# Two top-2 mixtures with eight experts: regions fixed per expert, slots by running rank, and nine whole tiles taken out of the first token half

## What was changed

- Every expert gets a fixed region of `slots_dram`, 2048 slots from `2048 * expert`. A token's slot is then its rank so far plus a constant, so slots are made four tiles (a group of 512 tokens) at a time, from running counts; layer norm statistics, turning, logits and routing go by such parts too. Row transfers of a group are issued once that group has its slots.
- After half of the tokens are routed, nine tiles that are already whole (all 128 slots taken, whichever expert has them) are listed, read when the first 16 row transfers have landed, and worked off ahead of the other 30. Which tile lies where is now a number in `tile_at`, so each tile is read with a transfer of its own (39 in place of 4).
- `b2` and `b1` lie beside `W1` and `W2` in one array, and the copy of a tile's weights (now 128x1156) brings them along; the table of biases per tile and the b2 product over all tokens go.
- The mixture's weights for the tokens are computed after the tile loop. In the closing additions ScalarE scales half of the returned rows.
- Both `slots_dram` (now 1 + 128 * 135 slots of 132 words each) are filled during a0. In f1 the subtracting part of the split of a1's weights goes from VectorE, ahead of the loop, to GpSimd, between its transfers of the loop. Fewer warming products (8 for 18), more output buffers (10 for 6).

```diff
-    GROUPS = ((0, 2), (2, 8), (8, 22), (22, PASSES))
-    WARM = 18
+    FIRST = -(-(K * TOKENS // 2 - E1 * (SLOTS - 1)) // SLOTS)          # 9
+    YBUF = 10
+    GROUPS = ((0, 1), (1, 2), (2, 4), (4, FIRST), (FIRST, FIRST + 1), (FIRST + 1, FIRST + 3), (FIRST + 3, FIRST + 6),
+              (FIRST + 6, FIRST + 12), (FIRST + 12, FIRST + 20), (FIRST + 20, PASSES))
+    EARLY, WARM = 14, 8
     def sync(sp):
-        sp.dma_start(slots_dram[:, :].rearrange("(p r) n -> p r n", p=P),
-                     empty[:, :].unsqueeze(1).to_broadcast([P, per, ROW])).then_inc(emptied, 16)
-        sp.dma_start(b1[:, :, :], w["b1"]).then_inc(w_loaded, 16)
-        sp.dma_start(b2[:, :], w["b2"]).then_inc(w_loaded, 16)
+        fr.load(sp)
         for e in range(E1):
             ...
+        sp.dma_start(w_all[:, :, B2:B1], w["b2"].unsqueeze(0).to_broadcast([P, E1, P])).then_inc(w_loaded, 16)
+        sp.dma_start(w_all[:, :, B1:ALL], w["b1"]).then_inc(w_loaded, 16)
         if early:
             early.sync(sp)
-        wait_sent(sp, rows_sent, 16 * (K * TILES - LAST))
-        wait_sent(sp, last_sent, 16 * LAST)
-        for g, (first, end) in enumerate(GROUPS):
-            sp.dma_start(xin[:, first:end, :], slots_dram[SLOTS * first:SLOTS * end, :]
-                         .rearrange("(a p) n -> p a n", p=P)).then_inc(x_loaded[g], 16)
+        sp.wait_ge(at_ready, 1)
+        numbers = [number(i) for i in range(FIRST)]
+        wait_sent(sp, first_sent, Front.HALF_SENT)
+        read(0, FIRST, numbers)
+        sp.wait_ge(at_ready, 2)
+        numbers = [number(i) for i in range(FIRST, FIRST + EARLY)]
+        wait_sent(sp, second_sent, Front.HALF_SENT)
+        read(FIRST, PASSES, numbers)
     def gpsimd(pool):
-        pool.wait_ge(slots_ready, 2)
-        for k in range(K):
-            for t in range(TILES):
-                pool.indirect_dma_start(slots_dram[:, :], ...)
+        for g in range(fr.groups):
+            pool.wait_ge(fr.slots_ready, g + 1)
+            pool.wait_ge(fr.rows_doubled, g + 1)
+            fr.scatter(pool, g)                                        # 8 indirect transfers
         for i in range(PASSES):
             pool.wait_ge(y_ready, i + 1)
             pool.indirect_dma_start(back_dram[:, :], ...)
+            if early and i in ASIDE:
+                early.rest(pool, ASIDE.index(i))
     def vector(dve):
+        fr.statistics(dve, step, 0)
+        fr.root(dve, step, 0)
+        fr.normalise(dve, 0)
+        fr.normalise(dve, 1)
+        fr.statistics(dve, step, 1)
+        routes(0)
+        fr.root(dve, step, 1)
+        routes(1)
+        whole_tiles()
+        dve.wait_ge(experts_ready, 1)
+        dve.wait_ge(w_loaded, 16 * (2 * E1 + 2))
         for i in range(WBUF):
             take_weights(i)
+        routes(2)
+        routes(3)
+        other_tiles()
+        dve.wait_ge(experts_ready, 2)
         xT_out(0)
         for i in range(PASSES):
-            if i + 1 < PASSES:
+            last_of_wave = i + 1 in (FIRST, PASSES)
+            if not last_of_wave:
                 xT_out(i + 1)
+            if i not in (0, FIRST):
+                y_out(i - 1)
             if i >= 1 and i - 1 + WBUF < PASSES:
                 take_weights(i - 1 + WBUF)
-            if i >= 1:
-                y_out(i - 1)
+            if last_of_wave:
+                y_out(i)
+                if i + 1 < PASSES:
+                    xT_out(i + 1)
```

More of the change, by code:

```diff
@@ L61, in __init__ @@
         self.stage_sems = []
-        self.indirect_sems = [ctx.enter_context(nc.semaphore(f"indirect{i}")) for i in range(8)]
-        self.indirect_counts = [0] * 8
+        self.indirect_sems = [ctx.enter_context(nc.semaphore(f"indirect{i}")) for i in range(12)]
+        self.indirect_counts = [0] * 12
     def sem(self, name):
@@ L166, in scalar, with rest, __init__, place @@
             high_part(lambda out, in_: act.activation(out, in_, ACT.Copy), parts[0], raw).then_inc(self.w_high, 1)
[L168 to L173, removed]
+    def rest(self, eng, i):
+        raw, parts = self.cuts[i]
+        if not i:
+            eng.wait_ge(self.loaded, self.LOADS * 16)
+            eng.tensor_scalar(self.bq[:, 1, :], self.bq[:, 0, :], -float(D1) ** -0.5, None, ALU.mult).then_inc(self.prepared, 1)
+        eng.wait_ge(self.w_high, i + 1)
+        rest_part(eng, parts[1], raw, parts[0]).then_inc(self.w_rest, 1)
+class Fills:
+    ROWS, PER = 5, Front.TILES_OUT
+    def __init__(self, core, names):
+        nc = core.nc
+        self.emptied = core.sem("emptied")
+        self.empty_filled = core.sem("empty_filled")
+        self.slots = [nc.dram_tensor(f"{n}_slots_dram", [1 + P * self.PER, Front.ROW], F32) for n in names]
+    def place(self, core, ctx):
+        self.empty = ctx.enter_context(core.nc.sbuf_tensor("empty", [P, self.ROWS, Front.ROW], F32))
+    def gpsimd(self, pool):
+        pool.memset(self.empty[:, :, 0:P], 0.0).then_inc(self.empty_filled, 1)
+        pool.iota(self.empty[:, :, P:Front.ROW].bitcast(I32), [[0, self.ROWS], [0, Front.ROW - P]], base=Front.NOWHERE,
+                  channel_multiplier=0).then_inc(self.empty_filled, 1)
+    def sync(self, sp):
+        sp.wait_ge(self.empty_filled, 2)
+        source = self.empty[:, :, :].rearrange("p a n -> p (a n)").unsqueeze(1)
+        for slots in self.slots:
+            sp.dma_start(slots[1:1 + P * self.PER, :].rearrange("(p r a) n -> p r (a n)", p=P, a=self.ROWS),
+                         source.to_broadcast([P, self.PER // self.ROWS, self.ROWS * Front.ROW])).then_inc(self.emptied, 16)
+        sp.wait_ge(self.emptied, 16 * len(self.slots))
+class OneFill:
+    def __init__(self, fills, i):
+        self.fills, self.slots_dram = fills, fills.slots[i]
+    def wait(self, eng):
+        eng.wait_ge(self.fills.emptied, 16 * len(self.fills.slots))
 def wait_sent(eng, sent, n):
@@ L388, in mixture_one @@
     weight = sb("weight", [P, K, TILES])
[L390 to L394, removed]
+    OUT, B2, B1 = F1, 2 * F1, 2 * F1 + P
+    ALL = B1 + FC1
+    w_all = sb("w_all", [P, E1, ALL])
+    wt = [sb(f"wt{i}", [P, ALL]) for i in range(WBUF)]
     xin = sb("xin", [P, PASSES, ROW])
@@ new lines, in number, with read @@
+        def number(i):
+            return sp.value_load(tile_at[0:1, i:i + 1], min_val=0, max_val=Front.TILES_OUT - 1)
+        def read(first, end, numbers):
+            for g, (a, b) in enumerate(GROUPS):
+                for i in range(max(a, first), min(b, end)):
+                    at = numbers[i - first] if i - first < len(numbers) else number(i)
+                    sp.dma_start(xin[:, i:i + 1, :], regions[:, ds(at, 1), :]).then_inc(x_loaded[g], 16)
+        sp.wait_ge(at_ready, 1)
+        numbers = [number(i) for i in range(FIRST)]
@@ L472, in gpsimd @@
             early.gpsimd(pool)
[L473 to L478, removed]
+        fr.fill(pool)
+        for g in range(fr.groups):
+            fr.number(pool, g)
         pool.memset(lower[:, :, :], 1.0).then_inc(lower_filled, 1)
@@ L488, in gpsimd @@
                            base=0, pattern=[[1, E1], [-1, E1]], channel_multiplier=0).then_inc(lower_ready, 1)
-        pool.wait_ge(emptied, 16)
-        pool.wait_ge(numbered, 2)
-        pool.wait_ge(rows_doubled, 1)
-        pool.wait_ge(slots_ready, 2)
-        for k in range(K):
-            for t in range(TILES):
[L495 to L498, removed]
+        fr.fills.wait(pool)
+        pool.wait_ge(fr.numbered, 2 * fr.groups)
+        for g in range(fr.groups):
+            pool.wait_ge(fr.slots_ready, g + 1)
+            pool.wait_ge(fr.rows_doubled, g + 1)
+            fr.scatter(pool, g)
         for i in range(PASSES):
@@ L504, in gpsimd @@
                                     oob_is_err=False).then_inc(y_sent[i % YBUF][0], 16)
+            if early and i in ASIDE:
+                early.rest(pool, ASIDE.index(i))
     def tensor(pe):
[L507 to L522, removed]
-                             stop=(d == TILES - 1), skip_group_check=True)
@@ L543, in tensor, with turned, logits, rank @@
-        wait_sent(pe, rows_sent, 16 * (K * TILES - LAST))
+        def turned(g):
+            fr.turn(pe, g, bank[g]).then_inc(fr.turned, 1)
+        def logits(g):
+            fr.logits(pe, g, bank[4 + g]).then_inc(fr.logits_done, 1)
+        def rank(g):
+            fr.rank(pe, g, bank[4 + g]).then_inc(fr.ranked, 1)
+        def count(half):
+            pe.wait_ge(fr.run_ready, 2 * half + 2)
+            pe.matmul(ps_count[half], core.ones[:, :], fr.run[:, 2 * half + 2, :], start=True, stop=True).then_inc(counted, 1)
@@ L544, in tensor @@
+        turned(0)
+        logits(0)
+        turned(1)
+        rank(0)
+        logits(1)
+        rank(1)
+        count(0)
+        turned(2)
+        logits(2)
+        turned(3)
+        rank(2)
+        logits(3)
+        rank(3)
+        count(1)
+        some = core.tri[:, :].unsqueeze(1).to_broadcast([P, 4, P])
         for i in range(WARM):
```

(131 more changed lines are left out.)

362 lines of the change are left out of this document (216 added, 146 removed).

## The program it belongs to

```python
def _L1_ffn_ref(x, Wg, bg, W1, b1, W2, b2):          # 8 experts, 128 -> 512 -> 128, top 2
    probs = softmax(x @ Wg + bg)
    h = relu(einsum('bsd,edf->bsef', x, W1) + b1)
    all_out = einsum('bsef,efd->bsed', h, W2) + b2
    top_vals, top_idx = top_k(probs, 2)
    weights = top_vals / (sum(top_vals) + 1e-09)
    return sum(all_out[top_idx] * weights)

x = x + 0.5 * _L1_ffn_ref(_layernorm(x), ...)        # f1
x = x + _L1_attn_ref(_layernorm(x), ...)             # a1
x = x + 0.5 * _L1_ffn_ref(_layernorm(x), ...)        # g1
```

## The kernel as it stood

| what | value |
|---|---|
| median of 3 runs | 1254.41 us (1254.29 to 1266.49) |
| profiled execution, own time / span | 1252.09 us / 1250.3 us |
| busy: PE, DVE, ACT, POOL | 982.0, 812.6, 573.8, 296.7 us |
| granted TensorE clock over the span | 0.879 of full |
| g1 from 1110 to 1120 us: PE busy, POOL busy, clock | 3.71 us, 7.67 us, 0.61 |
| g1 from 1120 to 1130 us: PE busy, POOL busy, clock | 0.00 us, 7.56 us, 0.50 |
| g1 from 1130 to 1140 us: PE busy, POOL busy, clock | 0.26 us, 7.63 us, 0.50 |

### Profiler output for the unedited kernel

One profiled execution on the slowest core, in us unless ns is written; L12 is line 12 of the kernel. 1 busy time (PEld: TensorE's weight loads), 2 busy tenths in 40 slices (PEclk: granted clock), 3 DMA queues, 4 the chain that ended last, 5 costly groups with the idle time before them and its releaser, 6 DMA issues.

```text
span 1250.3 us, 25112 instructions
## 1 busy us (share of the span) xinstructions
PE 982.0 (79%) x7978; PEld 738.3 (59%) x7978; DVE 812.6 (65%) x2665; ACT 573.8 (46%) x1503; POOL 296.7 (24%) x333
## 2 busy tenths in 40 slices
PE   4599866999996599895369918999999999624992
PEld 3245765667764245684249906666667666423992
DVE  4875787578775876787445554767777667561554
ACT  3202563356564201463125514777787778501551
POOL 1201117232201200200745523000000000055552
PEclk9699896699997699896579967999999999857997
DMA  8004016000006002208540116554335541554113
GB/s 229 1 0 114 1 48 168 1 1 2 2 1 177 20 0 61 54 1 176 165 115 29 32 69 185 153 169 119 120 118 153 169 119 52 89 169 119 31 34 105
DMA packets 131422, 105.39 MB, mean 84 GB/s; under 512 B 7988, under 2 KB 118108, under 8 KB 131317
## 3 DMA queue, kind: packets, MB, share of 16 engines
q1 hardware_dynamic: 126772, 95.55, 27.9%
q0 software_dynamic: 4544, 8.54, 2.1%
HBM read 66.14 MB, written 38.83 MB: 84 GB/s over the span
## 4 chain that ended last, share of the span: by engine, by line
PE 56%; DVE 21%; issue 11%; SPq 5%; ACT 3%; DMA 2%; POOL 2%; DVEq 0%; PEld 0%; POOLq 0%; ACTq 0%; PEldq 0%
PE psum L561 6%; PE psum L944 6%; PE psum L570 5%; PE psum L1029 5%; PE psum L1554 3%; PE psum L1603 3%; PE psum L322 2%; PE psum L2024 2%; PE psum L2069 2%; PE psum L2036 2%; DVE a_L L2194 2%; PE psum L1016 2%; SPq L454 1%; PE psum L324 1%; PE psum L323 1%
## 5 line engine op out<-in xcount | busy, mean ns | idle before, releaser
L1734 DVE TENSOR_REDUCE a_negmax<-psum 128x2 f32<-128x512 f32 x128 | 84.3, 685 | 37.1 <-PE psum L1554 36.4
L1171 DVE TENSOR_TENSOR g_S<-g_place,g_number 128x512 bf16<-128x512 f32 (+1 forms) x116 | 76.7, 701 | 17.6 <-PEq L939 6.0
L1683 ACT ACTIVATE a_PT<-psum 128x1024 f32<-128x1024 f32 x64 | 65.5, 1024 | 28.5 <-PE psum L1586 28.2
L601 ACT ACTIVATE g_hT<-psum,g_tile_bias 128x128 f32<-128x128 f32 x156 | 44.6, 368 | 73.1 <-PE psum L561 73.0
L1171 DVE TENSOR_TENSOR f_S<-f_place,f_number 128x512 bf16<-128x512 f32 (+1 forms) x100 | 66.2, 704 | 16.0 <-PEq L939 6.1
L2140 ACT ACTIVATE a_pr<-a_L,a_least 128x128 f32<-128x128 f32 x128 | 50.5, 395 | 54.3 <-DVE a_least L2194 54.2
L601 ACT ACTIVATE f_hT<-psum,f_tile_bias 128x128 f32<-128x128 f32 x156 | 44.6, 368 | 63.5 <-PE psum L561 63.5
L1554 PE MATMUL psum<-a_turned 24*128 24x256 f32 x256 | 59.6, 355 | 6.6 <-DVE a_negmax L1734 6.4
L2142 ACT ACTIVATE a_pr<-a_L,a_least 128x256 f32<-128x256 f32 x128 | 63.3, 495 | 0.0
L2024 PE MATMUL psum<-a_KT,a_Q 64*128 64x128 f32 (+1 forms) x512 | 59.6, 351 | 1.4 <-DVE a_least L2194 1.4
L2150 ACT ACTIVATE a_PT<-psum 128x384 f32<-128x384 f32 x128 | 55.6, 488 | 1.9 <-PE psum L2036 1.7
(11 more groups left out here) (528 smaller groups left out, 2879.8 us busy)
## 6 DMA issues: line engine op xcount, KB each, us to landing
z<-a_G SPq DMA_DIRECT2D x32, 512.0 KB, 3.3
a_X<-z SPq DMA_DIRECT2D x16, 1024.0 KB, 6.8
a_X<-z SPq DMA_DIRECT2D x16, 512.0 KB, 3.9
f_wgu<-in_gate_up SPq DMA_DIRECT2D x16, 384.0 KB, 6.6
z<-pad SPq DMA_DIRECT2D x6, 1024.0 KB, 9.8
g_wgu<-in_gate_up SPq DMA_DIRECT2D x16, 384.0 KB, 6.9
f_w<-in_W SPq DMA_DIRECT2D x16, 256.0 KB
g_w<-in_W SPq DMA_DIRECT2D x16, 256.0 KB
```

The lines of the kernel that those rows point to most:

```text
L601: act.activation(hT[:, i % 2, c, :], bank[i % 2][:, P * c:P * c + P], ACT.Relu, bias=tile_bias[:, c, i:i + 1]).then_inc(relu_done, 1)
L1171: return dve.tensor_tensor(S[:, slot, :].rearrange("p (t e n) -> p t e n", t=1, n=CAPACITY), bcast(place[:, ds(t, 1), CE * k:CE * k + CE], ...
L1683: act.activation(PT[m % 4][:, :, :, :].rearrange("p j t n -> p j (t n)"), core.psum[:, 2 + 2 * (u % 2):4 + 2 * (u % 2), :], ACT.Exp, scale ...
L1734: dve.tensor_reduce(negmax[:, :, h], bank[h % 2].rearrange("p (t n) -> p t n", n=SEQ), AX.X, ALU.max, negate=True).then_inc(max_done, 1)
```

## A guess before measuring

Row transfers were taken to bound the tile loop's start, TensorE the loop. Savings of 19 to 21 us in g1 and 16 to 18 in f1, summed as 36 us, gave 1218 us, range 1207 to 1238.

## On the chip

Change in run time: -3.0%.

| | before | after |
|---|---|---|
| median | 1254.35 us (4 executions) | 1213.91 us (4 executions, 1206.42 to 1216.36) |
| profiled execution, own time / span | 1252.09 / 1250.3 us | 1213.4 / 1211.7 us |
| busy: PE, DVE, ACT, POOL | 982.0, 812.6, 573.8, 296.7 us | 986.5, 822.6, 585.5, 295.5 us |
| granted clock over the span | 0.879 | 0.886 |

The ratio is 0.970, interval 0.965 to 0.974: faster. A second set of four executions gave a median of 1206.4 us and a ratio of 0.961, interval 0.955 to 0.966. Ratios leave out executions that are over 1.5% above the fastest of their kernel. Executions of one and the same kernel lie up to some 22 us apart here (before: 1239.75 to 1262.13 over 25 of them); the experiments on the fill show where 11 us of that can come from.

What follows compares the result with a forecast made beforehand.

Steps and rivals of the forecast that it cites:

- Nine tiles hidden: Tile loops of f1 and g1: nine tiles fit before the second half lands, 9 x 1.94 = 17.4 us per stage.
- the term for f1: f1: gains somewhat less than g1, 16 to 18 us, because a1's loads and casts precede its first wave.
- Early slots: g1 before the loop: first slots some 10 us earlier, last near 1118, second wave near 1144 us against 1149.3.
- the larger copies: Tile loop: larger weight copies could help make VectorE pace it at 2.5 us a tile; 2.0 us expected.
- Closing additions: End of g1: of eight pieces like the one of 1.15 us, ScalarE takes half, saving 2 us.
- The fill in a0 costs nothing: a0: the fill moved there is hidden and adds no time.
- The way to slower: First wave ending after 1160, VectorE pacing at 2.5 us a tile: 1275 us; slower by over 1% given 0.05.

## Looking back

### Why the prediction was right in its range, and where its parts missed

**Main cause.** In both mixtures the loop over tiles no longer waits for all slots and all row transfers: nine tiles run under the second half of the transfers, and the transfers start earlier. In g1 of the two profiles, 27.7 us went. The (second) loop turned its first tile 58.6 us into the stage in place of 69.2, which is 10.7 us; from there to the last product 30 tiles took 64.3 us where 39 took 80.3, which is 16.0 us; the closing part took 21.7 us for 22.6, which is the last 1.0. In f1 21.8 us went: 13.8, 6.6 and 1.4 by the same parts. Both halves were shown separately. With three tiles in the first wave in place of nine, f1 and g1 took 12.8 and 14.9 us longer, while the second wave started at the same time. With all row transfers held until every slot was known, the second wave started 17.9 and 18.1 us later and f1 and g1 took 15.9 and 19.7 us longer.

**Nine tiles hidden, 17.4 us a stage less a slower pace.** The prediction took 9 x 1.94 us out and set 2.0 us for each of the other 30. The wave did fit: it ended 0.3 us before the second half's rows landed. The pace was misread: 1.94 is 75.4 us over 39 tiles, but that stretch of the chain of waits holds the products of 37, 2.04 us each, and 39 tiles took 80.3 us in all. After the change a tile came every 2.10 us in the even part of g1's loop. Old and new pace were both set too low by about 0.1 us, so the net of 15 to 16 us fits the 16.0 measured in g1, in part by luck. In f1 the second wave took 73.0 us, 8.7 more than in g1, and the net was 6.6. The direction was right, and the term for f1 was mis-sized.

**Early slots: mis-sized, the largest error in g1's sum.** The prediction let VectorE block until the weights had loaded, 29 us into the stage, and so put the last slots at 40 us and the second wave at 66 us. Measured were 21.0, 30.7 and 60.0 us (the last by the chain of waits, as the forecast reads it). The step that failed is the loading time of the weights: in g1 VectorE did not wait for them at all. It copied them 0.77 us after its last step, the gap that it has ahead of most weight copies, which is 0.76 us. SyncE's timeline in g1, the kernel before and then the kernel after (the issue of the fill, of `b1` and of the first weights; then the first and the last weights and `b1`):

```profile
1078.95 0.53 SPq L449 DMA_DIRECT2D g_slots_dram<-g_empty  x1
1079.53 8.64 SPq L451 DMA_DIRECT2D g_b<-in_b  x1
...
1088.62 0.34 SPq L454 DMA_DIRECT2D g_w<-in_W  x1
```

```profile
1068.02 0.43 SPq L671 DMA_DIRECT2D g_w_all<-in_W  x1
...
1077.53 0.43 SPq L672 DMA_DIRECT2D g_w_all<-in_W  x1
...
1078.95 2.24 SPq L675 DMA_DIRECT2D g_w_all<-in_b  x1
```

Before, `b1` was held for 8.64 us behind the fill and the first weights were issued 10.5 us into the stage; after, they go out 0.8 us into it, and `b1`, behind them, is issued in 2.24 us. The weights start out 9.7 us earlier and are in use 10.1 us earlier. The prediction credited the missing fill with 2 us. As a result GpSimd had no gap between the halves, where the prediction gave it one.

**The loop's pace is VectorE's chain.** The prediction saw the larger copies (128x1156 for 128x1024; 0.80 us for 0.70) as a danger and gave them 0.06 us a tile, and g1's even part slowed by about as much, 2.10 us for 2.05. What paces the loop now is their place. The copy of a tile's weights now waits for an output taken out just before it, since `b2` sits in the same buffer. With a fourth buffer and the copy ahead of the take-out, a tile came every 1.90 us, less than before the change, with copies of the same size. So TensorE, whose records filled 20.00 of 20 us of the loop before the change, was not at its best pace there either. In this run g1's 30 tiles took 59.8 us for 64.6, TensorE alone was on the chain, and the whole kernel took 1194.8 us against 1206.4 beside it.

**Closing additions, 2 us a stage: mis-sized.** With half of the scaling on ScalarE, the additions after the last returned row took 5.7 us for 9.5 in g1. But those rows were back 10.4 us after the last product where it had been 7.6; why is not shown. The closing part of g1 took 21.7 us in the first profile of the changed kernel and 22.7 in the second, against 22.6, and that of f1 16.0 and 16.2 against 17.3.

**f1 gained 6 us less than g1.** The prediction forecast 3 to 4 less and blamed a1's loads and casts ahead of its first wave. The second wave there turned its first tile 59.5 us into the stage, hardly later than g1's 58.6. The loss is in the loop: 73.0 us for 30 tiles, where g1 took 64.3; before the change the two loops took 79.6 and 80.3 us. A part of it goes with GpSimd's subtractions, moved into the loop from VectorE by the change. The timelines of VectorE and GpSimd in f1 after the change, in the order of time:

```profile
675.16 0.81 DVE L927 COPY f_wt<-f_w_all 128x1156 f32 x1 [0.76 <-DVE f_y L921]
...
677.74 3.64 DVE L927 COPY f_wt<-f_w_all 128x1156 f32 x1 [1.11 <-issue]
```

```profile
677.41 0.97 POOL L726 DMA_INDIRECT f_back_dram<-f_y,f_xin  x1 [1.26 <-DVE f_y L921]
678.39 2.36 POOL L568 TENSOR_TENSOR early_wv_rest<-early_raw_wv,early_wv_high 128x1024 fp32r<-128x1024 f32 x1
```

The copy takes 3.64 us where its neighbour takes 0.81, and ends 0.6 us after the subtraction; two other copies, begun during subtractions of 2.4 us, took 2.03 and 2.02 us and ended 0.6 us after them too. These three excesses add up to 5.3 us. After the longest, TensorE had idled 3.25 us and its next products took 1.91 us for eight, in place of 1.06 to 1.16. The second profile has copies of 2.04, 2.02 and 3.64 us at the same places. The Trainium skill, page "SBUF — State Buffer", section "SBUF: two separate sides", says that VectorE and GpSimd share one pair of ports as an exclusive lock: a copy of fp32 within SBUF on VectorE, or a GpSimd operation, holds it for the whole instruction while the other blocks, and the one that starts first gets it. The first two copies agree with it. The third began 0.65 us ahead of its subtraction and was held all the same, which the rule does not explain by itself. No run took the subtractions out of the loop, so that they are the cause of f1's whole lag over g1 is argued, not shown.

**The fill in a0 costs nothing: right, as far as the runs can tell.** In the first profile a0 took 11 us longer, which looked like its price. It is not. The kernel before with both fills added took 1254.0 us against 1252.0 (ratio 1.001, interval 0.997 to 1.006, so that up to 7 us is not excluded by the medians) with a0 at 202.0 us, 0.9 us less than without. The changed kernel with the fills put off to 283 us still had an a0 of 213.8 us, and the changed kernel profiled again had 203.0. The 11 us are TensorE's clock: up to 238 us the work is the same in the profiles of before and after, then the granted clock rises from 0.50 to 1.00 near 238 us in some executions and near 265 us in others.

**The sum.** 1218 us was forecast; 1213.9 and, in the second set, 1206.4 were measured. The range of 1207 to 1238 holds the first and just misses the second. The likeliest value was too cautious: 20 us for g1 where 27.7 (26.2 in the second profile) were won, and 16 to 18 for f1 where 21.8 (22.7) were; these terms add up to 35 to 39 us, of which the sum took 36. In the first profile the lucky a0 of the kernel before and the unlucky one of the kernel after hid 11 us of that. The way to slower, with VectorE pacing the loop at 2.5 us a tile, had the right mechanism at a much smaller size: 2.10 us a tile in the even part of g1's loop, and 2.43 on average in f1's with the long copies in it.

### What to carry to other kernels

When a sorted layout makes everything wait for global counts, fixed regions with a running rank let the first parts go at once. What is won is the lead of the slowest serial issuer (here GpSimd, 1.3 us a transfer), plus the work that fits under it. Look at what stands ahead of a load in its queue: with a fill and a small load taken from the front of SyncE's queue, the weights were in use 10.1 us earlier. Where a copy refills a buffer that the step just before it still reads, add a buffer and put the copy first; it was worth 2.7 and 4.2 us in g1 and 7.0 and 6.1 us in f1 against the two profiles of the changed kernel. And count what a stretch of the chain of waits holds before dividing it by a number of tiles: it can enter a loop late and leave it early.

### What the runs showed of the hardware

- TensorE's clock can rise 27 us earlier or later in the same program with the same instructions: at half clock TensorE was busy 9.80 of 10 us (240 to 250 us) and stayed there, or did the same work at full clock. In eight profiles a0 took 202.0 to 203.0 us four times, 213.7 to 213.9 us three times and 211.1 us once. The Trainium skill, page "TensorE: Matmul & The Clock Gate", section "What's actually happening", says that the same kernel starts with a different number of half-clock products in different runs and puts the cost under 1% of a typical span. The size agrees, 11 of 1212 us or 0.9%, but here the late rise comes 265 us into the program and not at its start. So two profiles must be compared by stage before a difference of this size is explained.
- A large transfer holds up the issue of the next one: `b1`, 16 KB, took SyncE 8.64 us to issue just behind the fill of 2574 KB, and 2.24 us behind 512 KB of `b2`. In a0 the second fill took 17.14 us to issue just behind the first, of 8910 KB. While an issue is held, the timeline shows nothing else going out from SyncE.
- GpSimd's indirect transfers lost little beside VectorE's weight copies: mostly 1.28 us from start to start, 1.42 us for the one during the three copies at 1088.2 us, and 1.56 to 1.61 us for those that started 0.3 to 0.4 us after a copy (1111.58, 1115.70 and 1119.86 us). One that started with a copy, at 1113.14 us, took its usual 1.28.
